# Adding the causal mask while the maximum is taken, and moving two elementwise steps off VectorE, in an eight-core attention and expert kernel

### Which function is being tuned?

```python
qp = (layernorm(x) @ Wq + bq).reshape(B, T, H, hd)       # hd = 16
kp, vp = (ctx @ Wk + bk).reshape(...), (ctx @ Wv + bv).reshape(...)
att = einsum('bhqd,bhkd->bhqk', qp, kp) / sqrt(hd)
att = where(causal & mask, att, -1e9)                    # both per (query, key), the same for all heads
y = einsum('bhqk,bhkd->bhqd', softmax(att), vp) @ Wo + bo
x = x + tanh(g_xattn) * y
x = x + tanh(g_ffn) * experts(layernorm(x))              # router, dispatch, silu(gate) * fc, proj, collect
```

### What was edited?

In `maxima` the mask products are gone. The mask rows `shiftq[..., 8:128]`, which held 0 or -1 for each key and hold 0 or -2^30 now, are read by VectorE with the scores: one `tensor_tensor_reduce` for each head (128 x 120) adds mask and score and takes the maximum, four in the place of one reduction of four heads. The factor 2^30 moves into the causal table; the scale of the queries is divided by it, and the entries of `shift` are limited to 1. The first norm moves from VectorE (subtract, multiply) to ScalarE (`Identity` with scale `rstd` and bias `less`, minus mean times `rstd`, from two further GpSimd instructions). The low half of the keys moves from VectorE to GpSimd. The transpose of the second norm takes another PSUM bank, with waits to match; the table `shift` is copied by VectorE; some gathers of the last stage are issued at other points; and `rk`, `at`, `th` share one buffer with the new `masked`. The diff, without most of the buffer and semaphore lists:

```diff
...
@@ -119,7 +118,8 @@
         lgT = sb("lgT", [P, T])
         anyk = sb("anyk", [P, 2, TT])
         qscale = sb("qscale", [P, 2, TT])
-        maskneg = sb("maskneg", [P, 2, TT, SP2], BF16)
+        choice_rows = sb("choice_rows", [P, QCH * C])
+        masked = choice_rows[:, 0:2 * 4 * S2].rearrange("p (n h k) -> p n h k", n=2, h=4)
         shiftq = sb("shiftq", [P, 2, TT, H // MH, P], F32R)
         shiftT = sb("shiftT", [P, H // MH, T], F32R)
         xb = sb("xb", [P, 2, TT, C])
...
@@ -194,7 +194,7 @@
               for f in ("in", "max", "score", "out")}
         score_banks = ps["score"] + ps["max"]
         rank_bank = (ps["in"][1], ps["score"][0])
-        norm_bank = lambda b: ps["in"][0] if b == LAST - 1 else ps["out"][0]
+        norm_bank = lambda b: ps["in"][0] if b < LAST else ps["out"][0]
         slot_banks = (ps["in"], ps["max"])
         hidden_banks = ps["score"] + ps["in"]
         collect_banks = ps["in"] + ps["score"][:1]
...
@@ -346,7 +347,6 @@
                 if b >= 2:
                     gp.wait_ge(pe_b.sem, pe_b.upto("shT1", b - 2))
                 has = anyk[:, s].unsqueeze(2).broadcast_to([P, TT, S2])
-                nc.gpsimd.tensor_tensor(maskneg[:, s, :, 0:S2], allow[:, :, :], has, ALU.subtract)
                 for f in range(H // MH):
                     last = nc.gpsimd.tensor_tensor(shiftq[:, s, :, f, MH:P], allow[:, :, :], has, ALU.subtract)
                 last.then_inc(gps_r.sem, 1)
@@ -354,9 +354,20 @@
             def scale_in(b):
                 gp.wait_ge(dve_n.sem, dve_n.upto("aggr", b))
+                if b:
+                    gp.wait_ge(act_n.sem, act_n.upto("xn", b - 1))
+                nc.gpsimd.tensor_tensor(less[:, :], mv[:, :, 0], minus[:, :], ALU.mult)
                 nc.gpsimd.tensor_tensor(veps[:, :], mv[:, :, 1], epst[:, :], ALU.add).then_inc(gps_a.sem, 1)
                 gp.wait_ge(gps_a.sem, gps_a.upto("veps", b))
                 nc.gpsimd.tensor_tensor(rstd[:, :], veps[:, :], power[:, :], ALU.pow).then_inc(gps_a.sem, 1)
+                gp.wait_ge(gps_a.sem, gps_a.upto("rstd", b))
+                nc.gpsimd.tensor_tensor(less[:, :], less[:, :], rstd[:, :], ALU.mult).then_inc(gps_a.sem, 1)
+
+            def low_keys(b):
+
+                gp.wait_ge(act_a.sem, act_a.upto("khi", b))
+                nc.gpsimd.tensor_tensor(kcat[:, :, 2:4, :], kf[:, :].rearrange("p (h d) -> p h d", h=H).unsqueeze(2)
+                                        .broadcast_to([S2, H, 2, HD]), kcat[:, :, 0:2, :], ALU.subtract).then_inc(gps_k.sem, 1)
             def low_context(b):
@@ -408,6 +419,8 @@
                 prev, nxt, nxt2 = b >= 1, b + 1 < B, b + 2 < B
                 if nxt2 and b != 1:
                     allowed(b + 2)
+                if nxt:
+                    low_keys(b + 1)
                 if prev:
                     scale_out(b - 1)
                 if nxt2 and b == 1:
@@ -424,16 +437,17 @@
             nc.gpsimd.memset(ones[:, :], 1.0).then_inc(gps_c.sem, 1)
             nc.gpsimd.memset(power[:, :], -0.5)
+            nc.gpsimd.memset(minus[:, :], -1.0)
             nc.gpsimd.memset(epst[:, :], EPS).then_inc(gps_c.sem, 1)
             gp.wait_ge(gps_c.sem, gps_c.upto("scales"))
             nc.gpsimd.memset(vext[:, :, :, HD + 1:2 * HD], 0.0)
             nc.gpsimd.memset(vext[:, :, :, HD:HD + 1], 1.0)
             nc.gpsimd.memset(wr[:, :, E:2 * E], 0.0)
-            nc.gpsimd.memset(kbd[:, :, :].bitcast(F32), 0.0)
-            nc.gpsimd.memset(maskneg[:, :, :, S2:SP2], -1.0).then_inc(gps_c.sem, 1)
+            nc.gpsimd.memset(kbd[:, :, :].bitcast(F32), 0.0).then_inc(gps_c.sem, 1)
             scale_in(0)
-            gp.wait_ge(causal_in, 16 * len(CAUSAL))
+            gp.wait_ge(dve_c.sem, dve_c.upto("causal"))
             allowed(0)
+            low_keys(0)
             gp.wait_ge(act_c.sem, act_c.upto("k_hi"))
             nc.gpsimd.tensor_tensor(wkv[:, 1, :, 0:C], staged_k, wkv[:, 0, :, 0:C], ALU.subtract).then_inc(gps_c.sem, 1)
             gp.wait_ge(act_c.sem, act_c.upto("q_hi"))
@@ -456,11 +470,12 @@
             gp.wait_ge(pe_m.sem, pe_m.upto(f"ds{GB - 1}{CC - 1}", GROUPS - 1))
             gather(1)
             weigh(1)
+            gp.wait_ge(pe_m.sem, pe_m.upto("gf3", GROUPS - 1))
+            gather(2)
             weigh(2)
-            gp.wait_ge(pe_m.sem, pe_m.upto("gf4", GROUPS - 1))
-            gather(2)
             gp.wait_ge(pe_m.sem, pe_m.upto("gf7", GROUPS - 1))
             gather(3)
+            gp.wait_ge(pe_o.sem, pe_o.upto("pj1", GATHERED + 1))
             gather(GB)
         @block.scalar
@@ -488,6 +503,15 @@
                 if b >= 2:
                     act.wait_ge(pe_a.sem, pe_a.upto("kv", b - 1))
                 nc.scalar.copy(cT[:, 0], cin[:, b % 2]).then_inc(act_l.sem, 1)
+
+            def norm_in(b):
+                act.wait_ge(gps_a.sem, gps_a.upto("less", b))
+                if b:
+                    act.wait_ge(pe_a.sem, pe_a.upto("xnT", b - 1))
+                for t in range(TT):
+                    ins = nc.scalar.activation(xn[:, t, :], xin[:, b % 2, t, :], ACT.Identity, bias=less[:, t:t + 1],
+                                               scale=rstd[:, t:t + 1])
+                ins.then_inc(act_n.sem, 1)
             def inputs_turned(b):
                 act.wait_ge(pe_a.sem, pe_a.upto("xnT", b))
@@ -604,9 +628,7 @@
                 prev, cur, nxt = b >= 1, b < B, b + 1 < B
                 if nxt:
                     inputs_turned(b + 1)
-                if b == 0:
-                    act.wait_ge(shift_in, 16 * len(SHIFT))
-                    nc.scalar.copy(shift[:, :, :], staged_shift.rearrange("p (j k) -> p j k", j=MH)).then_inc(act_c.sem, 1)
+                    act.wait_ge(act_n.sem, act_n.upto("xn", b))
                 if b + 2 < B:
                     load(b + 2)
                 if 2 <= b < GB + 2:
@@ -644,12 +666,14 @@
                 if nxt:
                     turn_q(b + 1, 1)
                 if b + 2 < B:
+                    norm_in(b + 2)
                     split_context(b + 2)
                 if b == GB + 1:
                     exponentials(0)
             act.wait_ge(gps_c.sem, gps_c.upto("scales"))
             nc.scalar.activation(held_act[:, :], power[:, 0:1], ACT.Copy)
+            norm_in(0)
             inputs_turned(0)
             split_k(0)
...
@@ -709,25 +734,19 @@
             def moments_in(b):
                 dve.wait_ge(x_in[b % 2], 16 * (b // 2 + 1))
+                if b:
+                    dve.wait_ge(gps_a.sem, gps_a.upto("less", b - 1))
                 moments(b, xin[:, b % 2], stat, mv, dve_n)
-
-            def norm_in(b):
-                dve.wait_ge(dve_n.sem, dve_n.upto("aggr", b))
-                dve.wait_ge(gps_a.sem, gps_a.upto("rstd", b))
-                if b >= 1:
-                    dve.wait_ge(pe_a.sem, pe_a.upto("xnT", b - 1))
-
-                normed(xin[:, b % 2], mv, rstd, xn).then_inc(dve_a.sem, 1 if b else 2)
             def rows(b):
                 s = b % 2
                 dve.wait_ge(gps_r.sem, gps_r.upto("allow", b))
                 if b >= 2:
-                    dve.wait_ge(gps_r.sem, gps_r.upto("maskneg", b - 2))
+                    dve.wait_ge(gps_r.sem, gps_r.upto("mask", b - 2))
                 V.tensor_reduce(anyk[:, s], allow[:, :, :], AX, ALU.max).then_inc(dve_r.sem, 1)
                 dve.wait_ge(dve_r.sem, dve_r.upto("any", b))
-                V.tensor_scalar(qscale[:, s], anyk[:, s], HD ** -0.5, None, ALU.mult).then_inc(dve_r.sem, 1)
+                V.tensor_scalar(qscale[:, s], anyk[:, s], HD ** -0.5 / BIG, None, ALU.mult).then_inc(dve_r.sem, 1)
             def maxima(b, units):
@@ -735,9 +754,14 @@
                 for u in units:
                     t, quad = divmod(u, 4)
                     dve.wait_ge(pe_b.sem, pe_b.upto(f"max{u}", b))
-                    V.tensor_reduce(shiftq[:, s, t, quad // 2, 4 * (quad % 2):4 * (quad % 2) + 4],
-                                    ps["max"][u % 2][:, :].rearrange("p (h k) -> p h k", h=4)[:, :, 0:S2],
-                                    AX, ALU.max).then_inc(dve_b.sem, 1)
+                    if u == 0:
+                        dve.wait_ge(gps_r.sem, gps_r.upto("mask", b))
+                    for j in range(4):
+                        h = 4 * (quad % 2) + j
+                        ins = V.tensor_tensor_reduce(masked[:, u % 2, j], ps["max"][u % 2][:, j * SP2:j * SP2 + S2],
+                                                     shiftq[:, s, t, quad // 2, MH:P].bitcast(F32), 1.0, -3.0e38, ALU.add, ALU.max,
+                                                     shiftq[:, s, t, quad // 2, h:h + 1])
+                    ins.then_inc(dve_b.sem, 1)
             def low_inputs(b):
                 dve.wait_ge(act_a.sem, act_a.upto("xnT", b))
@@ -747,11 +771,12 @@
             def bias_k(b):
                 if b:
                     dve.wait_ge(pe_a.sem, pe_a.upto("kv", b))
+                    dve.wait_ge(gps_k.sem, gps_k.upto("klo", b - 1))
```

(68 more changed lines are left out.)

### What did one profiled run look like?

One profiled execution on the slowest core, in us unless ns is written; L12 is line 12 of the kernel. 1 busy time (PEld: TensorE's weight loads), 2 busy tenths in 40 slices (PEclk: granted clock), 3 DMA queues, 4 the chain that ended last, 5 costly groups with the idle time before them and its releaser, 6 DMA issues. The chain is left out here.

```text
span 266.3 us, 5277 instructions; the slowest of 8 cores (261.3 to 266.3 us)
## 1 busy us (share of the span) xinstructions
PE 240.2 (90%) x2035; PEld 197.5 (74%) x2035; DVE 204.9 (77%) x471; ACT 131.0 (49%) x263; POOL 96.5 (36%) x144
## 2 busy tenths in 40 slices
PE   5957799989999999999998999899999898996892
PEld 1745688968978978978976877778888476983772
DVE  2198888879898899897899896755578894844955
ACT  2363194485495495485394294275244453233410
POOL 5455352145146145144145030000134078664320
PEclk9998999999999999999999999999999999999998
DMA  6750374712623713003000000000000374223645
GB/s 144 192 143 0 65 193 104 191 55 62 171 68 62 188 52 60 5 0 56 12 0 1 2 0 2 0 2 0 0 2 0 116 184 137 42 81 117 142 99 197
DMA packets 24823, 19.64 MB, mean 74 GB/s; under 512 B 4192, under 2 KB 24032, under 8 KB 24800
## 3 DMA queue, kind: packets, MB, share of 16 engines
q1 hardware_dynamic: 18896, 13.42, 18.6%
q10 hardware_dynamic: 4944, 3.28, 5.9%
q0 software_dynamic: 960, 2.62, 4.3%
HBM read 14.60 MB, written 4.72 MB: 73 GB/s over the span
## 5 line engine op out<-in xcount | busy, mean ns | idle before, releaser
L738 DVE TENSOR_REDUCE shiftq<-ps_max 128x4 fp32r<-128x480 f32 x64 | 39.0, 651 | 7.9 <-PE ps_max L1207 7.8
L1207 PE MATMUL ps_max<-kbd,qT 128*128 128x256 f32 x128 | 34.6, 381 | 0.0
L378 POOL TENSOR_TENSOR veps<-mv,epst 128x2 f32<-128x2 f32 x8 | 1.6, 195 | 75.4 <-DVE mv L701 75.4
L1203 PE MATMUL ps_max<-maskneg,bigident 128*128 128x512 bf16 x64 | 25.3, 395 | 2.0 <-DVE shiftq L738 2.0
L1207 PEld LDWEIGHTS ps_max<-kbd,qT 128*128 128x128 f32 x128 | 25.4, 199 | 2.1 <-issue 0.3
L518 ACT ACTIVATE work<-ps_score 120x512 f32<-120x512 f32 x32 | 17.5, 610 | 6.6 <-PE ps_score L1233 6.6
L1384 PE MATMUL ps_out<-wp,hid 128*32 128x256 f32 x256 | 15.8, 383 | 4.4 <-DVE th L947 2.4
L1248 PE MATMUL ps_out<-work,vext 120*32 120x256 f32 x256 | 16.9, 384 | 2.5 <-ACT staged L545 1.9
L1185 PEld LDWEIGHTS ps_in<-ident_r,qcat 128*128 128x128 f32 x128 | 11.7, 139 | 8.7 <-issue 4.5
L531 ACT CAST qT<-ps_in 128x512 fp32r<-128x512 f32 x32 | 17.3, 598 | 1.2 <-PE ps_in L1185 1.2
L518 ACT ACTIVATE work<-ps_max 120x512 f32<-120x512 f32 x32 | 17.7, 625 | 0.0
(11 more groups left out here) (217 smaller groups left out, 669.6 us busy)
## 6 DMA issues: line engine op xcount, KB each, us to landing
wg<-in_L_ffn_w_gate SPq DMA_DIRECT2D x4, 512.0 KB, 4.2
wf<-in_L_ffn_w_fc SPq DMA_DIRECT2D x4, 512.0 KB, 6.2
wp<-in_L_ffn_w_proj SPq DMA_DIRECT2D x4, 512.0 KB, 7.6
xin<-in_x ACTq DMA_DIRECT2D x6, 256.0 KB, 2.8
out<-x SPq DMA_DIRECT2D x5, 256.0 KB
outputs<-staged SPq DMA_DIRECT2D x2, 512.0 KB, 4.6
out<-x ACTq DMA_DIRECT2D x3, 256.0 KB
in_rows<-in_ctx ACTq DMA_DIRECT2D x6, 120.0 KB, 3.5
```

Source lines behind the costliest of these rows:

```text
L738: V.tensor_reduce(shiftq[:, s, t, quad // 2, 4 * (quad % 2):4 * (quad % 2) + 4], ps["max"][u % 2][:, :].rearrange("p (h k) -> p h k", h=4) ...
L1203: mm(bank[:, :].rearrange("p (h k) -> p h k", h=4), bigident[:, :], maskneg[:, s, t, :].unsqueeze(1).broadcast_to([P, 4, SP2]), start=True ...
L1207: ins = mm(bank[:, p * 2 * SP2:(p + 1) * 2 * SP2], qT[:, g, t * P:(t + 1) * P], kbd[:, HP * g:HP * (g + 1), :].rearrange("p h k -> p (h k) ...
```

### How long did it take before?

| | |
|---|---|
| median of 3 runs | 269.58 us (268.84 to 271.26) |
| the profiled execution | 268.11 us, span of its slowest core 266.3 us |
| spans of the eight cores | 261.3 to 266.3 us, granted TensorE clock 0.980 to 0.994 |
| TensorE matmul busy | 240.2 us, 90% of the span |
| VectorE busy | 204.9 us, 77% |
| ScalarE busy | 131.0 us, 49% |
| GpSimd busy | 96.5 us, 36% |
| chain that ended last, shares named | PE 15%, VectorE 10%, issue 1%, ScalarE 1% |
| L738, VectorE's reductions in `maxima` | x64, 39.0 us, 651 ns each; idle before them 7.9 us |
| L1203, TensorE's mask products | x64, 25.3 us, 395 ns each; idle before them 2.0 us |
| L1207, the products of query and key there | x128, 34.6 us, 381 ns each |
| L706, VectorE, first norm | x16, 11.6 us, 766 ns each |

### What was expected?

TensorE and VectorE were taken as both nearly full in a step's first half, with `scores` waiting for VectorE's last maximum. The sum 8 x (1.6 - 0.3 + 0.2) = 12 us gave 281 us, range 265 to 297 us.

### Did it help?

The edit cost 5.2% of the run time.

The changed kernel takes 282.86 us (281.64 to 283.81, 4 runs) where the kernel before takes 269.21 us: a ratio of 1.052, with a 95% interval of 1.046 to 1.058. It is slower by about 14 us. The profiled execution's slowest core is core 1, with a span of 281.6 us; over the eight cores the spans grew from 263.7 to 276.4 us on average.

What follows compares the result with a forecast made beforehand.

Steps and rivals of the forecast that it cites:

- The 12 us forecast: Whole kernel: eight steps, each 1.6 us for later maxima, less 0.3 repaid, plus 0.2 for ScalarE's norm.
- The price of an instruction for each head: VectorE, maxima: four 120-column instructions, at least 0.195 us each; with the accumulator's handover taken as 0.24 us each, 0.95 a unit.
- a floor of 0.195 us: VectorE, maxima: least time for one 120-column instruction, with nothing for handing over its accumulated maximum.
- What the per-head maxima cost a step: VectorE, first half: eight units cost 2.7 us more against 1.07 us free; last maximum about 1.6 us later.
- What TensorE's saved products are worth: TensorE, first half: eight overlapping mask products of 0.39 us, about half of it counted, some 1.6 us a step.
- ScalarE's norm: ScalarE, just before the copy the next projection waits for: adds about 0.2 us a step.
- What I counted as nothing: The other PSUM bank and the moved gathers: no cost or gain.
- Relief on VectorE elsewhere: VectorE, mostly outside the maxima: low key halves (0.68 us) and first norm (1.80 us for two) leaving repay perhaps 0.3 us.
- The strongest way to the other side: Maxima instructions near 0.195 us, VectorE keeps up, TensorE's savings shorten steps about 0.7 us: 264 us; faster by over 1%: 0.15.

### Why was the prediction right in its sum and wrong in two of its terms?

The prediction said 281 us, between 265 and 297 us, and most likely slower. The change took 282.86 us against 269.21 us, a ratio of 1.052 (1.046 to 1.058). The direction, and its ground, held: `scores` of a step cannot start before the last maximum, and the change put more on the way there than it took off. But two terms were mis-sized in opposite directions, and the good sum owes much to luck. The 12 us forecast were to come from the steps alone. In an ordinary step of core 0 the forecast was 1.5 us and the trace shows 1.23 us, and the seven steps behind the first shifts grew by 8.2 us at the full clock. The rest came from things with no term in the sum: the mean span of the eight cores grew by 12.7 us, of which 10.2 us lie in these seven steps (2.0 us of them from a lower clock) and 2.8 us ahead of the first shifts, while the stage behind the steps took 0.4 us less.

**The main cause is two delays in the first half of a step: VectorE's four instructions a unit where it had one, and the norm on ScalarE just ahead of the copy that the next projection waits for.** The first acts in all eight steps, the second in the seven that have a next entry to prepare; the sum took both eight times. Undoing the first alone, with the mask products back on TensorE, brought the kernel from a ratio of 1.052 to 1.021, undoing the second alone to 1.035, and undoing both to 1.000 (0.996 to 1.004). At the full clock the seven steps took 147.4 us with the whole change, 143.3 us without the first delay, 142.9 us without the second and 137.9 us without both; before, 139.2 us. In an ordinary step of core 0, from one copy of the transposed maxima ("shifts") to the next and split at the copy of the turned inputs, the parts are:

| kernel | step, us | shifts to inputs | inputs to shifts | ratio to before |
|---|---|---|---|---|
| before | 19.73 | 11.71 | 8.02 | 1 |
| only the rest of the change | 19.31 | 11.26 | 8.05 | 1.000 |
| rest and norm on ScalarE | 20.42 | 12.37 | 8.05 | 1.021 |
| rest and per-head maxima | 20.09 | 11.27 | 8.82 | 1.035 |
| rest, no mask in the maxima at all | 18.90 | 11.27 | 7.62 | 0.995 |
| the whole change | 20.96 | 12.35 | 8.61 | 1.052 |
| the whole change, and on TensorE fillers as large as the mask products | 21.22 | 12.37 | 8.85 | 1.047 |

Each cause moves one of the two parts of the step and leaves the other alone. Together they cost 0.24 us a step less than the sum of both (19.31 + 1.11 + 0.78 = 21.20, measured 20.96).

**The price of an instruction for each head** was put at 0.24 us, with a guess for the accumulator, above a floor of 0.195 us. It was 0.203 us: the accumulator's read is an instruction of its own of 84 ns, but the next addition starts together with it, so that it does not add its length. This was 0.81 us a unit where I had 0.95. The Trainium skill, VectorE: DVE Perf Modes, section "Two Vector instructions with no wait between them", says that an operation which also writes out its accumulator is two instructions; this trace agrees, with 256 of each. By the Vector Engine (DVE) Microarchitecture Reference of the Trainium skill, section "Measured stream behaviour on trn2", built-in one- and two-source operations take 1.0417 ns a column and about 75 ns for each instruction; an estimate from that is 0.200 us for 120 columns, and the 0.203 us here agree with it.

**What the per-head maxima cost a step** was put at 1.6 us. The step shows 0.78 us against the kernel that has the mask products and the single reduction, half of that. It is the difference of two: against a kernel with the single reduction and no mask at all, the per-head instructions cost 1.19 us, and the mask products that they make needless give 0.41 us back. The reductions grew by 8 x 0.20 = 1.6 us, not by 2.7, of which VectorE's idle time could take part.

**What TensorE's saved products are worth.** The prediction called them real work on the path, some 1.6 us a step, and yet had no term for them in its sum. Taking the mask out with nothing in its place gained 0.41 us in an ordinary step and 3.2 us in all (267.6 against 270.8 us). Putting filler products of the same size back into the changed kernel cost 0.26 us a step. From the first product of the maxima to the copy of the shifts, in one such step of core 0, TensorE was busy in all of the 9.77 us with the mask products. Without them it was busy for 8.85 us, and the stretch still took 9.33 us: TensorE waited 0.33 us for ScalarE's copies of the queries and 0.15 us for VectorE's low half of the turned inputs, and its weight loads 0.20 us for a reduction. So more than one engine stood right behind TensorE there.

**ScalarE's norm** is the step that failed. The prediction saw that it stands just ahead of the copy that the next projection waits for, but gave it 0.2 us a step, with no row behind the figure; it cost 1.11 us (20.42 against 19.31 us), nearly all of the 1.14 us that its two instructions take on ScalarE. On VectorE they took up to 1.80 us, but ran beside TensorE's products. On ScalarE they stand behind the copies of the queries, which end 0.34 us after TensorE has run out of products. TensorE waited 5.7 us in four steps for them, 1.4 us each, and had never waited there before in those steps. The copy of the turned inputs stood 1.58 us after the step's first product before the change and 2.82 us after.

**What I counted as nothing.** Relief on VectorE elsewhere was put at 0.3 us a step; everything in the change but the two parts gives 0.42 us in an ordinary step but 1.3 us in all of the seven, and loses it before step 0's shifts: a ratio of 1.000 in all. The start is later: the copy of the shifts of step 0 comes at 31.6 us before and at 34.4 us after, on the mean of the cores. Of these 2.8 us, 1.0 us lies before step 0's turned inputs and 1.8 us between them and the shifts; about 1 us of the latter is there with only the rest of the change too, and fits the copy of a table, 1.04 us, that VectorE took over from ScalarE.

**The clock, which the prediction did not speak of.** Before the change all cores ran at a granted clock of 0.99 or 1.00 from 24 to 40 us; after it, most had 0.50 to 0.91 in one or both halves of that stretch, on a mix of the 1.2 and the 2.4 GHz level. Two cores of the same execution show its price: step 0 took 20.54 us on core 0, with a clock of 1.00 from 34 to 55.5 us, and 21.96 us on core 1, with 0.93. The seven steps behind the first shifts took 147.4 us on core 0 and up to 151.1 us on the others, 149.4 us on the mean; before, 139.2 us on all. So of the 10.2 us that they grew on the mean, 8.2 us are the two delays less the relief, and 2.0 us are the clock. With filler products in every step all cores took 149.1 us; their own price of 1.7 us over the seven steps ate the gain, and the time was that of the changed kernel within the intervals. The other kernels bear out that it is the taken products that had kept the clock up. In the four kernels with eight such products a step (before, the rest alone, the rest with the norm on ScalarE, the change with fillers) the clock was 1.00 on all cores from 32 to 40 us, and the seven steps agree over the eight cores to 0.1 us. In the three without them the lowest clock there was 0.96, 0.71 and 0.57, and the cores differ by 1.7 us (134.2 to 135.9 us, no mask), 2.3 us (142.9 to 145.2 us, per-head maxima) and 3.7 us (the whole change). So the kernels that have the mask products back gained the clock with them. Fillers in step 0 alone gave no clear answer: 147.5 to 151.5 us.

**What stays open.** With the rest and the per-head maxima the kernel took 7.9 us more than with the rest alone (278.7 against 270.8 us). Its seven steps account for 5.0 us at the full clock (142.9 us on core 3 against 137.9 us) and for 6.2 us on the mean of the cores (144.1 us; core 0, with a clock of 0.63 from 24 to 32 us, needed 144.8 us); step 0's shifts come 1.1 us later after their inputs on the mean. The remainder, and the 1.0 us by which the whole change delays step 0's inputs, are not taken apart. Part of the latter can be the low half of the first keys, now made by GpSimd: TensorE waited for it 0.5, 1.1 and 2.2 us on three of the eight cores.

The strongest way to the other side, with TensorE's savings shortening the steps to 264 us, needed VectorE to keep up. Its first premise held (0.203 us, near the floor) and its second did not: VectorE was 2 us lighter elsewhere, but in the stretch that leads to the last maximum its busy time grew, from 8.13 to 9.82 us of 10.55 us with the per-head maxima and the norm on VectorE. Nor were the saved products worth the 0.7 us a step that it took.

### What carries over to other kernels?

When work moves to an engine with time to spare, look at where it lands in that engine's order and who waits for it there: 1.14 us on an engine that is half idle cost 1.11 us a step, because they stood between one engine's result and the other's next input. Work taken from an engine that is busy 100% of a stretch can be worth much less than its own length, when other engines are nearly as full or hold the engine's next inputs; here products put at 1.6 us were worth 0.41 us. Equal busy sums over a kernel (204.9 and 204.6 us for VectorE) say nothing of either.

### What was not expected of the hardware?

- A read of the accumulator of 84 ns hides behind the next instruction: 128 x 120 additions with a running maximum follow each other every 0.203 us.
- The low key halves take 1.28 us on GpSimd and 0.68 us on VectorE. No engine waited for those of the later entries; for the first one TensorE waited, on three of the eight cores.
- With fewer products in step 0 the granted clock was 0.50 from 24 to 32 us on core 3 where it had been 1.00, though TensorE's records show it busy 6.82 of 8.00 us there, against 6.50 us before; it had 22 products there against 41, each of which lasts longer at the lower clock, so busy time does not tell the two apart. The kernel had also come less far, as its step 0 began 2.6 us later on this core.
